# Graph network with expert layers on one core: node chains cut into single operations, applied dense products dealt out among the edge chunks

## The chip, the cores and the metric

The kernel runs on one core of a Trainium2 chip. The metric is the device time of one execution in microseconds (us). The kernel before was timed in three runs: 1120.22, 1118.09 and 1119.1 us, median 1119.1 us.

## The reference

3125 nodes with 256 features, 50,000 edges sorted by destination, all in float32. The features are layer-normed, go through two graph convolutions and are added to the input; then follow a layer norm and eight experts, mixed by a softmax.

```python
for W, b, g, be in ((W1, b1, ln_g1, ln_b1), (W2, b2, ln_g2, ln_b2)):
    h_res = h
    xw = h @ W
    msg = (dis[row] * ew * dis[col])[:, None] * xw[row]
    agg = segment_sum(msg, col, num_segments=N) + (dis * dis)[:, None] * xw
    h = _safe(agg + b)
    h = _safe(_layernorm(h, g, be))
    h = _safe(_safe(jax.nn.relu(h)) + h_res)
...
w = softmax(mean(x) @ Wr + br)
h = relu(bn(x @ W1[e] + b1[e])); h = relu(bn(h @ W2[e] + b2[e])); y = h @ Wo[e] + bo[e]
out = sum over e of w[e] * y[e]
```

Here `dis = rsqrt(segment_sum(ew, col) + 1)`.

## The kernel before, in words

Nodes lie in 25 tiles of 128. Edges lie in 56 groups of 7 chunks of 128. The 35 groups with the highest destinations are worked off edge by edge, from the last to the first: 245 chunks in 35 steps of 7. For a chunk GpSimd (POOL) gathers 128 rows of a table in HBM into one of 14 slots of `ring` (L665), VectorE (DVE) builds a one-hot matrix that holds the weights (L1533), and TensorE (PE) multiplies the two (L1029). After each step DVE adds the sum to `agg` (L1596, `take`). GpSimd may be 14 chunks ahead of PE.

Edges into the first four tiles go another way in layer 1. In steps 0 to 21, among the chunks, 168 dense products (L1049) build the matrix `dense_A` in pieces: ScalarE (ACT) makes the wide one-hots (L795, L797; 7 buffers), DVE the others (L1541), and DVE adds each piece to `dense_A` (L1563); a piece may not be more than two ahead of DVE in PSUM. Then `dense_A` is applied: 100 matmuls for layer 1 (L1059, steps 12 to 25, `APPLY`) and 100 for layer 2 (L1069), these from step 28 on (`EARLY_FROM`) as far as the rows are there, the rest behind the last step (`LATE_TILES`, `LAST_TILES`). Each matmul of float32 shows as two records.

When a block of node tiles has all its edges (`B1`, at step `K1`), its node chain runs. On DVE: `conv`, `clean_conv` (two operations), `block_stats`, `block_rstd`, then, when ACT has normed the rows (L781), `gain_and_shift` (two operations) and `relu_and_residual` (two). PE transposes the rows (L1085), multiplies them by the weights of layer 2 (L1095), ACT scales them into `t2st`, SP stores them in the table of layer 2, and DVE copies them to `agg` (`own_rows`, L1666). What stands where is written out by step and chunk in the code of each engine; every engine works its own list in order.

Layer 2 runs its 245 chunks among the experts of seven blocks (`B2`): `reach(k, e)` says how many chunks are done after expert `e` of block `k`. The node chain of block `k + 1` runs beside block `k`: convolution at expert 1, gain at 4, residual at 5, second norm at 6, transposes at 7. Between the hidden products of an expert and its output products PE does the chunks that `reach` gives it.

Ahead of layer 1 DVE works out places, masks and flags of the groups (L1387 to L1414) and then the degrees (L1446); `dis` comes from them, then the table of layer 1, then the first gather.

## Time and profile before

| | |
|---|---|
| median of three runs | 1119.1 us |
| profiled execution: its time | 1117.52 us |
| profiled execution: its span | 1115.7 us |
| PE busy | 953.7 us (85%) |
| DVE busy | 784.9 us (70%) |
| ACT busy | 607.6 us (54%) |
| POOL busy | 530.2 us (48%) |

The span runs from the first to the last instruction of the profiled execution, which is 1.8 us shorter than its time. Busy shares are means over stages that have different limits; the stages are read from the rows below.

### The profile page before, as it was taken

The page shows a single profiled execution, that of the slowest core. Times are in us where ns is not written, and L with a number is a line of the kernel's source. Part 1 is how long each engine was busy: PE and PEld are TensorE (multiplying, and loading weights), DVE is VectorE, ACT ScalarE, POOL GpSimd, SP SyncE. Part 2 cuts the span into 40 slices and gives each one's busy share as a digit, 9 for nine tenths or more (in the row PEclk, how much of TensorE's full clock was granted, in tenths as well). Part 3 has the DMA queues.
Part 4 walks back from the last instruction along what each step waited for, and adds up shares of the span by engine and source line. Part 5 has one row for each costly group of instructions (what it writes and reads, how often), then busy time and mean ns, then how long its engine had stood idle before and what let it go on. Part 6 is the DMA issues. An engine that isn't in the chain of part 4 may idle for free.

```text
span 1115.7 us, 16047 instructions
## 1 busy us (share of the span) xinstructions
PE 953.7 (85%) x5193; PEld 810.8 (73%) x5193; DVE 784.9 (70%) x2069; ACT 607.6 (54%) x1050; POOL 530.2 (48%) x567
## 2 busy tenths in 40 slices
PE   2960768799899899839779999999999999899898
PEld 1850647586677777728568888888888888787797
DVE  6886688957666776447675787778778787666654
ACT  3635888979682111124455454555555556566565
POOL 7402777776455777146734765566466630000000
PEclk9975999899999989879899998999999999999999
DMA  6207734443235564233313323322322410000000
GB/s 183 79 23 248 224 100 138 121 134 107 83 97 182 169 185 128 71 90 116 100 43 104 95 82 90 101 77 80 120 76 84 139 53 1 18 30 1 20 1 15
DMA packets 65424, 106.15 MB, mean 95 GB/s; under 512 B 10111, under 2 KB 49494, under 8 KB 65342
## 3 DMA queue, kind: packets, MB, share of 16 engines
q0 software_dynamic: 23520, 64.26, 19.7%
q1 hardware_dynamic: 41822, 40.87, 11.3%
q8 instruction: 44, 0.72, 0.3%
q14 instruction: 38, 0.31, 0.1%
HBM read 88.78 MB, written 16.31 MB: 94 GB/s over the span
## 4 chain that ended last, share of the span: by engine, by line
PE 54%; DVE 23%; ACT 10%; issue 6%; DMA 4%; POOL 3%; DVEq 1%; SPq 0%; ACTq 0%; POOLq 0%
PE psH L1145 17%; PE psE L1029 12%; PE psY L1145 8%; PE psY L1049 4%; ACT hid L869 4%; PE psH L1059 4%; PE psY L1069 3%; DMA ring<-table,srcs 3%; POOL ring L665 2%; DVE onehot L1533 2%; PE psN L1095 2%; DVE hid_lo L1778 2%; ACT hid_hi L872 2%; DVE acc L1849 2%; PE psN L1156 1%
## 5 line engine op out<-in xcount | busy, mean ns | idle before, releaser
L665 POOL DMA_INDIRECT ring<-table,srcs x490 | 496.0, 1012 | 348.0 <-PE psE L1029 160.9
L1029 PE MATMUL psE<-ring,onehot 128*128 128x256 f32 x980 | 261.1, 394 | 51.9 <-DMA ring<-table,srcs 49.4
L869 ACT ACTIVATE hid<-psH,hid_b,hid_s 128x512 f32<-128x512 f32 (+2 forms) x224 | 162.9, 727 | 181.9 <-PE psH L1145 160.7
L1029 PEld LDWEIGHTS psE<-ring,onehot 128*128 128x128 f32 x980 | 185.2, 196 | 99.7 <-issue 58.9
L1778 DVE TENSOR_TENSOR hid_lo<-hid,hid_hi 128x512 fp32r<-128x512 f32 (+2 forms) x224 | 140.3, 634 | 147.5 <-ACT hid_hi L872 147.1
L1533 DVE TENSOR_SCALAR onehot<-iota,dm,ew 128x128 f32<-128x128 f32 x490 | 148.2, 355 | 1.5 <-issue 0.5
L1145 PE MATMUL psY<-w_hi,hid_hi 128*128 128x256 f32 x400 | 121.2, 303 | 20.0 <-DVE hid_lo L1778 20.0
L872 ACT ACTIVATE hid_hi<-hid 128x512 fp32r<-128x512 f32 (+2 forms) x224 | 131.2, 586 | 7.1
L1049 PE MATMUL psY<-early_lo,early_hi 128*128 128x100 f32 (+17 forms) x336 | 111.5, 421 | 21.5 <-DVE dense_A L1563 21.5
L1145 PE MATMUL psY<-w_hi,hid_lo 128*128 128x256 f32 x400 | 115.1, 288 | 0.0
L1145 PE MATMUL psY<-w_lo,hid_hi 128*128 128x256 f32 x400 | 115.0, 288 | 0.0
L797 ACT ACTIVATE early_lo<-early_lo,early_hi 128x100 f32<-128x100 f32 (+17 forms) x168 | 102.8, 612 | 5.6
L795 ACT ACTIVATE early_lo<-early_lo,early_hi 128x100 f32<-128x100 f32 (+17 forms) x168 | 85.5, 509 | 34.1 <-PE psY L1049 33.4
L1145 PEld LDWEIGHTS psY<-w_hi,hid_hi 128*128 128x128 f32 x400 | 78.1, 195 | 27.1 <-DVE hid_lo L1778 25.9
L1049 PEld LDWEIGHTS psY<-early_lo,early_hi 128*128 128x128 f32 x336 | 66.4, 204 | 39.4 <-DVE dense_A L1563 29.0
L1145 PE MATMUL psH<-hnT_hi,w_hi 128*128 128x512 f32 (+2 forms) x224 | 86.5, 386 | 4.1 <-ACT hid L869 4.1
L1145 PE MATMUL psH<-hid_hi,w_hi 128*128 128x512 f32 (+2 forms) x224 | 85.8, 383 | 4.8 <-DVE hid_lo L1778 4.8
L1849 DVE SCALAR_TENSOR_TENSOR acc<-psY,gate,acc 128x256 f32<-128x256 f32 x200 | 83.4, 476 | 8.3 <-PE psY L1145 7.0
L1145 PE MATMUL psH<-hnT_lo,w_hi 128*128 128x512 f32 (+2 forms) x224 | 84.0, 375 | 0.0
L1145 PE MATMUL psH<-hnT_hi,w_lo 128*128 128x512 f32 (+2 forms) x224 | 83.9, 374 | 0.0
L1145 PE MATMUL psH<-hid_hi,w_lo 128*128 128x512 f32 (+2 forms) x224 | 83.1, 371 | 0.0
L1145 PE MATMUL psH<-hid_lo,w_hi 128*128 128x512 f32 (+2 forms) x224 | 82.7, 369 | 0.0
(265 smaller groups left out, 1487.8 us busy)
## 6 DMA issues: line engine op xcount, KB each, us to landing
ring<-table,srcs POOLq DMA_INDIRECT x490, 2.8
early_lo<-in_L_ffn_W SPq DMA_DIRECT2D x16, 256.0 KB, 7.7
hn<-in_x SPq DMA_DIRECT2D x6, 512.0 KB, 8.6
normed<-hn SPq DMA_DIRECT2D x6, 512.0 KB, 3.1
table<-agg SPq DMA_DIRECT2D x6, 512.0 KB, 5.2
h_res<-resid SPq DMA_DIRECT2D x5, 512.0 KB, 4.9
h_res<-normed SPq DMA_DIRECT2D x4, 512.0 KB, 5.6
early_lo<-table SPq DMA_DIRECT2D x1, 2048.0 KB, 11.1
```

What stands on the lines that cost most here:

```text
L665: p.indirect_dma_start(ring[:, m % RING, :], None, table[layer], bass.IndirectOffsetOnAxis(ap=srcs[:, col:col + 1], axis=0)).then_inc(s_ga ...
L795: a.activation(oh, iota_d[:, 0:w], ACT.Abs, bias=nkey[:, g, cc:cc + 1]).then_inc(s_dense_abs, 1)
L797: a.activation(oh, oh, ACT.Relu, bias=ewd[:, g, cc:cc + 1], scale=newd[:, g, cc:cc + 1]).then_inc(s_dense_d, 1)
L869: a.activation(hid[:, m, 0:w], psH[:, m, 0:w], ACT.Relu, bias=hid_b[:, l, col:col + 1], scale=hid_s[:, l, col:col + 1]).then_inc(s_hid_fre ...
L872: a.activation(hid_hi[l][:, m, 0:w], hid[:, m, 0:w], ACT.Copy).then_inc(s_hid_hi, 1)
L1029: q.matmul(psE[:, m % 2, 0:D], onehot[:, mc % RING, :], ring[:, mc % RING, :], start=c == 0, stop=c == C - 1).then_inc(s_used, 1)
L1049: q.matmul(psY[:, p % 2, 0:w], one_hot_s[n % NS], one_hot_d[n % ND][:, 0:w], start=c == first, stop=c == first + count - 1).then_inc(s_den ...
L1059: last = q.matmul(psH_f[:, t * D:(t + 1) * D], dense_A[:, j, t * T:(t + 1) * T], t1_copy[j], start=j == 0, stop=j == NT - 1)
L1145: last = q.matmul(ps, lhsT, rhs, start=start and i == 0, stop=stop and i == 2)
L1533: v.tensor_scalar(onehot[:, m % RING, :], iota[:, :], dm[:, col:col + 1], ew[:, col:col + 1], ALU.is_equal, ALU.mult).then_inc(s_oh, 1)
L1778: v.tensor_tensor(hid_lo[l][:, m, 0:w], hid[:, m, 0:w], hid_hi[l][:, m, 0:w].bitcast(F32), ALU.subtract).then_inc(s_hid_lo, 1)
L1849: last = v.scalar_tensor_tensor(acc[par][:, t, :], psY[:, u, (t % 2) * D:(t % 2 + 1) * D], gate[par][:, t, e:e + 1], acc[par][:, t, :], AL ...
```

## The change

Four things are changed.

- In layer 1 the node chain of the first four blocks is cut into single operations, one per chunk, and ACT's norm stands behind chunk 5 and not at the end of the step. Blocks 5, 6 and 7 start at steps 27, 28 and 32 in place of 28, 30 and 33; from block 4 on, transposes, tables, stores and copies of rows come one step earlier.
- PE takes the matmuls of `dense_A` one or two at a time behind each chunk, and not 8 to 12 at the end of a step. Those for layer 2 start at step 27 and take in tiles 7 and 8: 84 stand in steps 27 to 34 (before, 76 in steps 28 to 34), 12 and 4 behind them (before 20 and 4).
- In layer 2 `reach` runs between the numbers of chunks that the next blocks need. Chunks done after each expert, before and after:

```
block 1: 58 70 76 83 90 96 103 110         58 70 75 80 85 91 96 101
block 2: 117 123 130 137 144 150 157 164   106 112 118 124 130 136 142 148
block 3: 170 177 184 191 197 204 211 218   154 161 168 176 184 192 200 208
block 4: 224 231 238 245 245 245 245 245   216 224 226 229 231 234 237 239
block 5: 245 ...                           242 245 ...
```

- On DVE the wide iota, the places and the masks are moved from ahead of the degrees to behind the scaling of the table.

```diff
-K1 = [5, 10, 16, 20, 24, 28, 30, 33, OG]
+K1 = [5, 10, 16, 20, 24, 27, 28, 32, OG]
-EARLY_BLOCKS, EARLY_FROM, EARLY_STEPS = 5, 28, 7
+EARLY_BLOCKS, EARLY_FROM, EARLY_STEPS = 5, 27, 8
-EARLY_TILES += [t for t in range(DT - 1) if t not in EARLY_TILES]
+EARLY_TILES += [t for t in range(DT - 1) if t not in EARLY_TILES] + [7, 8]
...
+    H_STEP = [k + 2 if spread else k + 1 for k, spread in zip(K1, SPREAD)]
...
# reach
-    steps, step = 4 * NE - 6, NE * (k - 1) + e - 1
-    return min(OCH, second[1] + (OCH - second[1]) * step // steps)
+    b = k if e > AT_CONV else k - 1
+    if b >= len(B2) - 2:
+        return OCH
+    here = max(K2[b + 1] * C, FIRST_REACH[-1] + 12 * (AT_CONV + 1))
+    there = K2[b + 2] * C
+    return here + (there - here) * ((e - AT_CONV - 1) % NE + 1) // NE
...
# PE, at the end of each step before, behind each chunk now
-            for t in range(DT):
-                if i in APPLY[t]:
-                    at, n = i - APPLY[t][0], len(APPLY[t])
-                    apply_first(t, at * NT // n, (at + 1) * NT // n)
+                for t in range(DT):
+                    if i in APPLY[t]:
+                        at, n = (i - APPLY[t][0]) * C + c, len(APPLY[t]) * C
+                        apply_first(t, at * NT // n, (at + 1) * NT // n)
+                if EARLY_FROM <= i < EARLY_FROM + EARLY_STEPS:
+                    at, n = (i - EARLY_FROM) * C + c, EARLY_STEPS * C
+                    apply_early(at * len(EARLY) // n, (at + 1) * len(EARLY) // n)
             for b in range(NB1):
-                if i + 1 == min(K1[b] + 3, OG) and K1[b] < OG:
+                if i == min(H_STEP[b], OG - 1) and K1[b] < OG:
                     transpose_h(b)
...
# DVE, behind chunk c of step i
-                    if SPREAD[b] and (i, c) == (K1[b], 1):
-                        clean_conv(n, o)
-                    if SPREAD[b] and (i, c) == (K1[b], 3):
-                        block_stats(n, hc[:, o:o + n, :])
-                    if SPREAD[b] and (i, c) == (K1[b], 5):
-                        block_rstd(n, s_stat, b + 1)
-                    if SPREAD[b] and (i, c) == (K1[b] + 1, 1):
-                        gain_and_shift(0, b)
-                    if SPREAD[b] and (i, c) == (K1[b] + 1, 4):
-                        relu_and_residual(0, b)
+            elif at == 1:
+                find_bad(n, o)
+            elif at == 2:
+                clear_bad(n, o)
+            elif at == 3:
+                block_stats(n, hc[:, o:o + n, :])
+            elif at == 5:
+                block_rstd(n, s_stat, b + 1)
+            elif at == C + 1:
+                gain(0, b)
+            elif at == C + 2:
+                shift(0, b)
+            elif at == C + 3:
+                relu(0, b)
+            elif at == C + 4:
+                residual(0, b)
...
# ACT
+                    if (i, c) == (K1[b], 5 if SPREAD[b] else 3):
+                        norm(0, b)
-                if i + 1 == min(K1[b] + 1, OG):
+                if i + 1 == K1[b] == OG:
                     norm(0, b)
...
# DVE, ahead of the degrees; all of it now stands behind the scaling of the table
-        v.tensor_copy(iota_d[:, 0:NT * WIDTH_MAX], flat(ring)[:, 0:NT * WIDTH_MAX].bitcast(I32)).then_inc(s_iota_d, 1)
-        pre(v.tensor_tensor(r, gmin, low[:, :], ALU.max))
-        pre(v.tensor_copy(gint[:, 0, :], r))
-        pre(v.tensor_scalar(gint[:, 1, :], gint[:, 0, :], 7, None, ALU.arith_shift_right))
-        pre(v.tensor_copy(r, gint[:, 1, :]))
-        pre(v.tensor_scalar(places[:, :], r, float(D), None, ALU.mult))
...
-        for mask in (mask_hi, mask_lo):
-            pre(v.scalar_tensor_tensor(mask[:, :], tile_g, float(DT), mask[:, :], ALU.is_ge, ALU.mult))
-            pre(v.tensor_scalar(mask[:, :], mask[:, :], flag[:, 1:2], None, ALU.mult))
```

On PE at the end of step 16 and the start of step 17: `psE<-ring,onehot` is a chunk, `psY<-early_lo,early_hi` a dense product, `psH<-early_lo,dense_A` a matmul that applies `dense_A`. Before:

```order
L1029 MATMUL psE<-ring,onehot 128x256
L1049 MATMUL psY<-early_lo,early_hi 128x400
L1059 MATMUL psH<-early_lo,dense_A 128x256 x8
L1029 MATMUL psE<-ring,onehot 128x256
L1049 MATMUL psY<-early_lo,early_hi 128x400
```

The same engine and place now:

```order
L1035 MATMUL psE<-ring,onehot 128x256
L1055 MATMUL psY<-early_lo,early_hi 128x400
L1065 MATMUL psH<-early_lo,dense_A 128x256 x2
L1035 MATMUL psE<-ring,onehot 128x256
L1055 MATMUL psY<-early_lo,early_hi 128x400
L1065 MATMUL psH<-early_lo,dense_A 128x256
```

The eight matmuls in a row have become one or two behind each chunk.

On DVE in step 17, the second half of the chain of block 2 (the lines that write `hc`) among one-hots and pieces of `dense_A`. Before:

```order
L1563 TENSOR_TENSOR dense_A<-dense_A,psY 128x25x16
L1646 TENSOR_TENSOR hc<-hc,gvec 128x1024
L1647 TENSOR_TENSOR hc<-hc,gvec 128x1024
L1533 TENSOR_SCALAR onehot<-iota,dm,ew 128x128
L1541 TENSOR_SCALAR early_hi<-iota,early_hi 128x128
L1563 ISA
L1563 TENSOR_TENSOR dense_A<-dense_A,psY 128x25x16
```

The same engine and place now:

```order
L1580 TENSOR_TENSOR dense_A<-dense_A,psY 128x25x16
L1669 TENSOR_TENSOR hc<-hc,gvec 128x1024
L1550 TENSOR_SCALAR onehot<-iota,dm,ew 128x128
L1558 TENSOR_SCALAR early_hi<-iota,early_hi 128x128
L1580 ISA
L1580 TENSOR_TENSOR dense_A<-dense_A,psY 128x25x16
L1673 TENSOR_TENSOR hc<-hc,gvec 128x1024
```

A piece of `dense_A` is now added between the two operations.

On PE at the end of layer 1, from the last step's chunks on; `psN<-ident,hc` and `psH<-ident,hc` are transposes, `<-gW_sb,hT` the table of layer 2, `psY<-agg,dense_A` the matmuls that apply `dense_A` to it. Before:

```order
L1029 MATMUL psE<-ring,onehot 128x256 x7
L1085 MATMUL psN<-ident,hc 128x128 x4
L1095 MATMUL psN<-gW_sb,hT 128x256 x4
L1069 MATMUL psY<-agg,dense_A 128x256 x32
L1085 MATMUL psH<-ident,hc 128x128 x2
L1095 MATMUL psH<-gW_sb,hT 128x256 x2
L1069 MATMUL psY<-agg,dense_A 128x256 x4
```

The same engine and place now:

```order
L1035 MATMUL psE<-ring,onehot 128x256
L1073 MATMUL psY<-agg,dense_A 128x256 x2
L1115 MATMUL psN<-gW_sb,hT 128x256 x4
L1073 MATMUL psY<-agg,dense_A 128x256 x12
L1105 MATMUL psH<-ident,hc 128x128 x2
L1115 MATMUL psH<-gW_sb,hT 128x256 x2
L1073 MATMUL psY<-agg,dense_A 128x256 x4
```

Behind the last chunk stood 36 of these matmuls and the transposes of block 7; now 18 stand there, and the transposes are in step 33.

## Rows read from the trace of the kernel before

**Rows 1.** Waits of PE, 200 to 380 us: total, times, longest
```profile
PE psY L1049 <- DVE dense_A L1563: 13.7, 8, 4.0
```

**Rows 2.** Waits of PE, 380 to 457 us
```profile
PE psE L1029 <- DMA ring<-table,srcs: 7.5, 7, 1.8
```

**Rows 3.** Busy time by stage of layer 1
```profile
core 0: us, PE busy (x) PEld busy (x) DVE busy (x) ACT busy (x) POOL busy (x), PEclk, DMA share, GB/s
102.90:220.90 118.00, 87.40 (x374) 70.49 (x375) 92.36 (x310) 99.14 (x213) 90.51 (x91) 0.89 0.53 162
220.90:351.10 130.20, 121.61 (x476) 89.90 (x475) 86.89 (x264) 97.22 (x163) 75.67 (x78) 0.97 0.36 107
351.10:384.00 32.90, 32.90 (x160) 29.07 (x160) 22.74 (x63) 3.81 (x8) 24.25 (x25) 1.00 0.57 176
384.00:456.90 72.90, 65.39 (x282) 53.84 (x280) 43.39 (x123) 13.18 (x24) 52.64 (x53) 0.93 0.54 163
456.90:485.10 28.20, 22.16 (x90) 18.13 (x90) 11.27 (x33) 3.08 (x7) 0.00 (x0) 0.88 0.17 53
```

**Rows 4.** Timeline of POOL: start, duration, instruction, idle before
```profile
109.56 0.95 POOL L665 DMA_INDIRECT ring<-table,srcs  x1 [0.30 <-issue]
```

**Rows 5.** Chain that ended last, ahead of layer 1: start, duration, work
```profile
75.85 0.42 DVE early_lo L1389
...
77.33 0.23 DVE gnum L1395
...
80.85 0.23 DVE mask_hi L1411
```

**Rows 6.** Timeline of PE, steps 15 to 17
```profile
266.23 0.60 PE L1029 MATMUL psE<-ring,onehot 128*128 128x256 f32 x2
266.66 0.79 PE L1049 MATMUL psY<-early_lo,early_hi 128*128 128x375 f32 x2
...
274.78 1.14 PE L1049 MATMUL psY<-early_lo,early_hi 128*128 128x400 f32 x2 [2.36 <-DVE dense_A L1563]
...
279.45 3.62 PE L1059 MATMUL psH<-early_lo,dense_A 128*128 128x256 f32 x16
...
291.23 0.98 PE L1049 MATMUL psY<-early_lo,early_hi 128*128 128x425 f32 x2 [4.00 <-DVE dense_A L1563]
```

**Rows 7.** Timeline of DVE, step 17
```profile
284.31 0.57 DVE L1563 TENSOR_TENSOR dense_A<-dense_A,psY 128x400 f32 x1 [2.92 <-PE psY L1049]
287.63 1.23 DVE L1646 TENSOR_TENSOR hc<-hc,gvec 128x1024 f32<-128x1024 f32 x1 [2.75 <-ACT hc L781]
```

**Rows 8.** Timeline of ACT, steps 16 and 17
```profile
284.21 0.65 ACT L795 ACTIVATE early_lo<-early_lo,early_hi 128x425 f32<-128x425 f32 x1 [3.13 <-PE psY L1049]
...
285.54 2.06 ACT L781 ACTIVATE hc<-hc,bnmr,brstd 128x256 f32<-128x256 f32 x4
```

**Rows 9.** Timeline of PE, end of layer 1
```profile
460.70 1.12 PE L1085 MATMUL psN<-ident,hc 128*128 128x128 f32 x4 [3.85 <-DVE hc L1654]
462.59 3.75 PE L1095 MATMUL psN<-gW_sb,hT 128*128 128x256 f32 x8 [0.78 <-ACT hT L803]
466.14 14.18 PE L1069 MATMUL psY<-agg,dense_A 128*128 128x256 f32 x64
...
483.09 1.99 PE L1069 MATMUL psY<-agg,dense_A 128*128 128x256 f32 x8 [0.89 <-DVE agg L1666]
```

**Rows 10.** Timeline of DVE, end of layer 1
```profile
457.39 0.47 DVE L1596 SCALAR_TENSOR_TENSOR agg<-psE,mask_hi,agg 128x256 f32 x1
...
470.62 0.43 DVE L1654 SCALAR_TENSOR_TENSOR hc<-hc,h_res 128x256 f32<-128x256 f32 x1
```

**Rows 11.** Timeline of PE in layer 2: blocks 1 and 4, experts 5 to 7
```profile
673.74 0.39 PE L1145 MATMUL psY<-w_hi,hid_hi 128*128 128x256 f32 x1 [0.23 <-DVE hid_lo L1778]
...
948.12 0.39 PE L1145 MATMUL psY<-w_hi,hid_hi 128*128 128x256 f32 x1 [1.61 <-DVE hid_lo L1778]
...
968.40 0.58 PE L1145 MATMUL psY<-w_hi,hid_hi 128*128 128x256 f32 x1 [2.29 <-DVE hid_lo L1778]
```

More of the change, by code:

```diff
@@ L138, in reach @@
         return FIRST_REACH[e]
[L139 to L143 removed]
+    if k == 1 and e <= AT_CONV:
+        return FIRST_REACH[-1] + 12 * (e + 1)
+    b = k if e > AT_CONV else k - 1
[4 more added lines that the diff above has]
+    return here + (there - here) * ((e - AT_CONV - 1) % NE + 1) // NE
 for _k in range(len(B2) - 1):
@@ L1062, in apply_first, with apply_second, apply_early, apply_rest @@
                 last.then_inc(s_apply, 1)
-        def apply_second(tiles):
+        def apply_second(j, t):
+            return q.matmul(psY_f[:, t * D:(t + 1) * D], dense_A[:, j, t * T:(t + 1) * T], agg_t[:, j, :],
+                            start=j == EARLY_TILES[0] and t % 2 == 0,
+                            stop=j == LAST_TILES[-1] and (t % 2 == 1 or t == DT - 1))
+        EARLY = [(j, t) for j in EARLY_TILES for t in range(DT)]
+        def apply_early(first, end):
+            for n in range(first, end):
+                j, t = EARLY[n]
+                if n == 0:
+                    pe.wait_ge(s_dense_take, DG * NPART)
+                if t == 0:
+                    pe.wait_ge(s_own, 1 + [j in range(s, s + w) for s, w in B1].index(True))
+                apply_second(j, t)
+        def apply_rest(tiles):
             for j in tiles:
                 for t in range(DT):
-                    last = q.matmul(psY_f[:, t * D:(t + 1) * D], dense_A[:, j, t * T:(t + 1) * T], agg_t[:, j, :],
-                                    start=j == EARLY_TILES[0] and t % 2 == 0,
-                                    stop=j == LAST_TILES[-1] and (t % 2 == 1 or t == DT - 1))
+                    last = apply_second(j, t)
             return last
@@ L1660, in low_weights, with first_part, spread_chain @@
                             ALU.subtract).then_inc(s_w_lo, 1)
+        def first_part(b):
+            n, o = B1[b][1], SLOT1[b]
+            if B1[b] in DENSE_BLOCKS:
+                nth = DENSE_BLOCKS.index(B1[b]) + 1
+                dense_add(nth, psH_f, B1[b][0], sum(B1[b]))
+                dve.wait_ge(s_dense_add, nth)
+            conv(0, b)
+            if not SPREAD[b]:
+                clean_conv(n, o)
+                block_stats(n, hc[:, o:o + n, :])
+        def spread_chain(b, at):
+            n, o = B1[b][1], SLOT1[b]
+            if at == 0:
+                dve.wait_ge(s_take, K1[b])
+                first_part(b)
+            elif at == 1:
+                find_bad(n, o)
+            elif at == 2:
+                clear_bad(n, o)
+            elif at == 3:
+                block_stats(n, hc[:, o:o + n, :])
+            elif at == 5:
[8 more added lines that the diff above has]
+                residual(0, b)
         def own_rows(b):
@@ L1694, in _ @@
             for b in range(NB1):
[L1695 to L1708 removed]
+                if i + 1 == K1[b] and not SPREAD[b]:
+                    dve.wait_ge(s_take, i + 1)
+                    first_part(b)
             for b in range(NB1 - 1):
[L1710 removed]
+                if i == H_STEP[b] + 2 < OG:
                     dve.wait_ge(s_take, i + 1)
                     own_rows(b)
[L1713 to L1723 removed]
+        block_rstd(B1[-1][1], s_stat, NB1)
+        for b in range(NB1 - 1):
+            if H_STEP[b] + 2 >= OG:
+                own_rows(b)
+        gain(0, NB1 - 1)
+        shift(0, NB1 - 1)
+        relu(0, NB1 - 1)
+        residual(0, NB1 - 1)
         onehots(1, 0, AHEAD)
@@ L1796, in _ @@
         block_rstd(B2[0][1], s_stat, NB1 + 1)
-        gain_and_shift(1, 0)
-        relu_and_residual(1, 0)
+        gain(1, 0)
+        shift(1, 0)
+        relu(1, 0)
+        residual(1, 0)
         start_x1(0)
@@ L1837, in _ @@
                 if node and e == AT_GAIN:
-                    gain_and_shift(1, k + 1)
+                    gain(1, k + 1)
+                    shift(1, k + 1)
                 if node and e == AT_X1:
```

105 lines of the change are left out of this document (49 added, 56 removed).

## Prediction

> **What bounds the kernel now.** I read the busy time by stage first, then the waits of PE, then the timelines of the engines around the longest waits, last the chain ahead of layer 1.
>
> The stages of layer 1 have different bounds [rows 3]. From 102.9 to 220.9 us (steps 0 to 11) POOL starts 91 gathers. One takes 0.95 us and the next starts 0.30 us behind it [rows 4], 1.25 us in all; 91 of them are 114 of the 118 us: the gathers bound this stage. From 220.9 to 351.1 us (steps 12 to 21) 78 gathers are 97.5 of 130.2 us, while PE is busy for 121.6: PE bounds it. Its granted clock is 0.97 on the mean, so it ran at the lower of its two levels for (1 - 0.97) x 2 x 130.2 = 7.8 us and lost half of that, 3.9 us. From 351.1 to 384.0 us PE is busy throughout. From 384.0 to 456.9 us (steps 27 to 34) 53 gathers are 66 and PE 65.4 of 72.9 us: near to both bounds. PE waits there for gathers, 7.5 us in 7 waits [rows 2], at a clock of 0.93, which is 10.2 us at the lower level. From 456.9 to 485.1 us no gather runs and PE works off what is left of `dense_A`, with node work of blocks 7 and 8 between.
>
> In the stage that PE bounds, one wait matters: for DVE to add a piece to `dense_A`, 13.7 us in 8 waits between 200 and 380 us [rows 1]. The two largest are 2.36 and 4.00 us [rows 6], and each has the clock at its lower level behind it. The timelines show how the second comes about. At 279.45 us PE begins the 16 records of eight applied matmuls, 3.5 us. Meanwhile it does no dense product, so ACT stands 3.13 us for a free one-hot buffer, and its norm of block 2 comes behind that, at 285.54 us for 2.06 us [rows 8]. DVE stands 2.92 us for the dense product, then 2.75 us for the norm, and then does gain and shift in one go, 1.23 us each [rows 7]. The piece of `dense_A` behind them is late, and PE waits 4.00 us.
>
> In layer 2 PE is busy without a break in blocks 1 to 3, where 6 or 7 chunks stand ahead of the output products. Blocks 4 and 5 have no chunks left for the experts at which the node chain is heaviest, and PE waits there for `hid_lo`, from 1.61 us at expert 5 of block 4 to 2.29 at expert 7 [rows 11].
>
> **The change part by part.** *Ahead of layer 1.* On the chain six operations from 75.85 to 77.33 us and four more of 0.23 to 0.26 us from 80.85 us (1.06 us with gaps) [rows 5] go behind the scaling of the table. No engine reads what moved before the gathers begin: the cover is the storing of the table, during which DVE's list would otherwise run out. The first gather comes 1.48 + 1.06 = **2.5 us earlier**. If the wide one-hots of ACT, whose key stays where it was, were late for the first dense product, up to 2.5 us of it would be lost at first; the gathers bound the next 12 steps, so PE makes it up.
>
> *Dense stretch.* The applied matmuls, one or two per chunk, no longer keep dense products away for 3.5 us; norm comes a chunk earlier; gain and shift have a piece of `dense_A` between them, the other two operations also. So both causes of the 2.36 and 4.00 us waits go: 6.4 us, and most of the 3.9 us that the clock cost, say 3.4. The sum is 9.8; single operations of over 1.2 us are left on DVE, so I take **9 us**. Bounds: all waits of rows 1 and all that the clock cost, 13.7 + 3.9 = 17.6 us, and, from below, a loss of 3 us, one norm chain in ACT's way at a worse place. What is late next: ACT, busy 97 of 130 us, and the wide one-hots that it makes; 97 us of work in 121 leaves room.
>
> *Cost of the single matmuls.* In a row, 64 records take 14.18 us [rows 9], 0.22 us each, 0.44 a matmul. Where chunks and dense products already alternate, a chunk's two records begin at 266.23 us and the next product at 266.66 [rows 6]: 0.43 us, the same price. So I charge nothing for 184 matmuls that now stand among others (100 in layer 1's apply, 84 for layer 2). The Trainium skill (TensorE: Matmul & The Clock Gate, Single matmul latency) says that a stream of matmuls hides the drain of each and an isolated one can't; by it every interleaved matmul that stands alone would cost more. Its price here, from rows, is the third rival.
>
> *Steps 27 to 34.* PE gets 84 matmuls in place of 64 up to the last chunk: + 20 x 0.44 = 8.8 us. The table of block 4 (8 matmuls, 3.5 us) moves ahead of step 27, the transposes of block 7 come in, 1.1 us. PE's 65.4 us become 71.8, against 72.9 us that the stage lasts. The matmuls now stand between chunks, where PE waited 7.5 us for gathers, and fill these waits. I take **1.5 us lost**; bounds 0 (gathers bound it as before) and 7 (the work comes on top of the waits: 71.8 + 7.5 - 72.9 = 6.4).
>
> *End of layer 1.* Counted from the last chunk, the last matmul of `dense_A` ended 28.2 us later. Now: 2 matmuls 0.9 us and block 7's table 1.8 make 2.7. Then ACT scales the rows and takes the root for block 8, and DVE works out its norm numbers and copies block 7's rows. Before, the end of this table (466.34 us) [rows 9] and the end of block 8's chain (471.05) [rows 10] lay 4.7 us apart, of which five operations at 0.43 us come behind the copy: 2.6 us are left, so 5.3 us. Then 12 matmuls x 0.44 = 5.3: 10.6. PE has stood for 2.6 us; after the 3.85 us wait before, 8 records took 3.75 us in place of 1.8 [rows 9], and the clock of the stage (0.88) gives 6.8 us at the lower level, 3.4 lost. I charge 2.5: 13.1. Block 8's rows are ready: 5.3 + 5 x 0.43 = 7.5 us behind the last chunk. From its transposes to the end it takes what it took, 485.1 - 480.3 = 4.8: 17.9 us. **10.3 us gained**; bounds 12.8 (no loss of clock) and 8. The gathers of layer 2 and the chain of its first block hang on the same instructions, so both move with it.
>
> *Layer 2.* The chunks are the same 245. Passes 1 and 2 lose 9 and 7 of them, 3, 4 and 5 get 6, 4 and 6. Where PE is busy throughout, a chunk costs 0.44 us wherever it stands. In block 4 experts 4 to 7 get 2, 3, 3 and 2, with DVE's one-hots beside them, so I count half of their 4.4 us as filled waits, and 1.3 us in block 5 for three chunks ahead of its first expert. Against that, in block 1 seven chunks just hid the chain: PE still waited 0.23 us at expert 6 [rows 11], and now there are five; 1 us lost. Net **2.5 us gained**; bounds: 9 gained (the three idles and the clock behind them), 4 lost (9 chunks taken from experts 4 to 7 of blocks 1 and 2 x 0.44, none of the idle filled).
>
> Sum: -2.5 - 9 + 1.5 - 10.3 - 2.5 = -22.8 us. Against the profiled execution's 1117.5 us (1.8 us over its span) that is 1094.7; the median of the runs stands 1.6 us above that execution, so 1096.3, rounded to **1096 us**.
>
> **The rivals.** *A: the dense stretch does not get shorter.* The wait is only moved: with the chain cut up DVE is late for more pieces by less, or ACT's one-hots take PE's place as the bound. For it: ACT and DVE are busy 97 and 87 of 130 us. Against: both largest waits have a cause that goes. Gain 0 to 2 in place of 9: 1104 us.
>
> *B: steps 27 to 34 fill up.* SP loads expert weights at the start of this stage, the DMA share is 0.54 and the clock 0.93 [rows 3]. PE, now with 71.8 us of work, never catches up: 6.4 in place of 1.5 lost, and 8 in place of 10.3 gained behind it: 1103.5 us. The Trainium skill (DMA: Bandwidth & Descriptors, Issuing engines are not separate DMA queues) says that transfers of all engines share the same 16 DMA engines, which speaks for the late gathers; the waits of rows 2 agree.
>
> *C, the other side: each of the 184 interleaved matmuls pays its drain.* A chunk's two records last 0.60 us where the next product begins after 0.43 [rows 6]; if these 0.17 us were paid by every matmul, that is 31 us, against 22.8: 1127 us, slower. It decides from 22.8 / 184 = 0.12 us per matmul. Against it: the spacing of 0.43 us where chunk and product alternate.
>
> *D: more than forecast.* The waits of rows 1 and the clock go altogether, the end of layer 1 keeps its clock, block 4 of layer 2 is filled: 17 + 12.8 + 5 + 2.5 = 37 us: 1082.
>
> *E: it doesn't do what it says.* Blocks 5 to 7 start earlier only if their edges are there; the order has them there, so the tail can't stay as it is. If only the prologue's part showed: 1117 us.
>
> **How the numbers follow.** Forecast 66% (1088 to 1103), A 12%, B 10%, D 7%, C 3%, E 2%. The range is 1085 to 1109 us: below it lies part of D, above it C, E, and A with B together. This kernel's runs tell 0.2% (2.2 us) from no change. Forecast, A, B and D are all faster; E is near the same, C slower: faster 0.95, same 0.02, slower 0.03.
>
> **What would show it.** Prologue: the first gather at 100.5 and not 103 us. Dense stretch: steps 12 to 21 last 121 us, the waits for `dense_A` after 220 us sum to under 2 us, and the clock stays at its upper level there. Single matmuls: records of `dense_A` 0.22 us apart from what stands before them. Steps 27 to 34: 73 to 75 us. End: 18 us from the last chunk to the last matmul of `dense_A`. Layer 2: waits at experts 5 to 7 of block 4 down from 1.6 to 2.3 to about 1 us, new ones under 1 us in block 1. The forecast is wrong if the stage from 220.9 us still lasts 128 us or more, or if PE waits 5 us in blocks 1 to 3.

## The result and the profile after

The changed kernel takes 1090.39 us (median of 4 runs, 1088.85 to 1092.18) where the kernel before, beside it, takes 1118.59 us (4 runs, 1114.19 to 1120.22). The ratio is 0.9754, 95% interval 0.9722 to 0.9787: 28.2 us less, of which I had forecast 22.8. Its profiled execution spans 1089.0 us.

I split both profiles at the same points of the program. A stage's length is the distance of its marks, so it doesn't depend on where the span begins. Each is read from one execution of each kernel; how far the same stage lies apart in other runs of the same code is said below.

| stage (us) | before | after | difference | forecast |
|---|---|---|---|---|
| start to the first reduction of the degrees (not changed) | 74.0 | 72.0 | -2.0 | 0 |
| from there to the first gather | 29.0 | 26.4 | -2.6 | -2.5 |
| first gather to first chunk | 6.9 | 7.5 | +0.6 | 0 |
| steps 0 to 11 | 111.0 | 113.4 | +2.4 | 0 |
| steps 12 to 21 | 130.2 | 119.5 | -10.7 | -9 |
| steps 22 to 34 | 105.7 | 104.1 | -1.6 | +1.5 |
| last chunk to last matmul of `dense_A` | 28.2 | 17.1 | -11.1 | -10.3 |
| from there to the end (layer 2) | 630.6 | 629.0 | -1.6 | -2.5 |

The busy time by stage after the change, in the columns of [rows 3] (steps 0 to 11, 12 to 21, 22 to 26, 27 to 34, the end of layer 1):

```profile
105.90:219.30 113.40, 86.79 (x374) 68.63 (x375) 88.58 (x291) 94.27 (x201) 87.81 (x84) 0.93 0.48 145
219.30:338.80 119.50, 117.32 (x476) 88.44 (x475) 84.56 (x257) 97.88 (x162) 77.43 (x79) 1.00 0.39 117
338.80:378.20 39.40, 36.59 (x176) 32.04 (x175) 27.94 (x75) 4.83 (x9) 29.72 (x30) 1.00 0.59 181
378.20:442.90 64.70, 64.66 (x306) 56.77 (x305) 43.72 (x121) 12.87 (x24) 47.80 (x48) 1.00 0.56 171
442.90:460.00 17.10, 13.03 (x51) 10.02 (x49) 8.36 (x28) 2.48 (x6) 0.00 (x0) 0.90 0.22 65
```

In steps 12 to 21 PE has the same matmuls (476 records) and is busy 4.3 us less, most of it since its clock is granted in full (1.00 for 0.97). In steps 27 to 34 it is busy throughout, 64.66 of 64.70 us, where it had waited for gathers. The waits of PE, as in [rows 1], here for steps 12 to 21 alone, then for steps 22 to 34:

```profile
PE psY L1055 <- DVE dense_A L1580: 2.2, 2, 1.2
```

```profile
PE psE L1035 <- DVE onehot L1550: 2.8, 1, 2.8
```

The first was 8.5 us in 5 waits before, between the same marks. The second is new. The timelines of PE and of DVE at step 24 tell what it is:

```profile
365.14 0.60 PE L1065 MATMUL psH<-early_hi,dense_A 128*128 128x256 f32 x2
368.54 0.70 PE L1035 MATMUL psE<-ring,onehot 128*128 128x256 f32 x2 [2.81 <-DVE onehot L1550]
```

```profile
363.22 1.23 DVE L1669 TENSOR_TENSOR hc<-hc,gvec 128x1024 f32<-128x1024 f32 x1 [1.63 <-ACT hc L785]
...
367.00 1.23 DVE L1683 SCALAR_TENSOR_TENSOR hc<-hc,h_res 128x1024 f32<-128x1024 f32 x1
368.15 0.60 DVE L1550 TENSOR_SCALAR onehot<-iota,dm,ew 128x128 f32<-128x128 f32 x2
```

Block 4's chain is not cut up. DVE waits for the norm and then does four operations in one go, and the one-hot comes behind them all, 4.9 us after the first began.

The end of layer 1 on PE, to be read against [rows 9]:

```profile
443.64 1.89 PE L1115 MATMUL psN<-gW_sb,hT 128*128 128x256 f32 x8
448.14 7.13 PE L1073 MATMUL psY<-agg,dense_A 128*128 128x256 f32 x24 [2.61 <-DVE agg L1729]
455.12 0.38 PE L1105 MATMUL psH<-ident,hc 128*128 128x128 f32 x2
456.06 1.10 PE L1115 MATMUL psH<-gW_sb,hT 128*128 128x256 f32 x4 [0.56 <-ACT hT L807]
458.06 1.99 PE L1073 MATMUL psY<-agg,dense_A 128*128 128x256 f32 x8 [0.89 <-DVE agg L1729]
```

The wait of 3.85 us for `hc` is gone. The 2.61 us for the copied rows that I had worked out is there, and 24 records take 7.13 us, about 1.8 more than at full clock.

### The profile page after: what moved, and what is told of

Its sections match the earlier page's. It is cut to its first block, busy times and chain, and to the rows that moved or that the text cites. A ratio compares the mean times of both kernels' runs of the same rounds, so it can differ in the third digit from the quotient of the medians.

```text
span 1089.0 us, 16055 instructions
## 1 busy us (share of the span) xinstructions
PE 941.4 (86%) x5193; PEld 803.0 (74%) x5193; DVE 784.1 (72%) x2069; ACT 607.9 (56%) x1050; POOL 535.6 (49%) x567
## 4 chain that ended last, share of the span: by engine, by line
PE 57%; DVE 22%; ACT 8%; issue 5%; POOL 3%; DMA 3%; DVEq 0%; SPq 0%; ACTq 0%; POOLq 0%
PE psH L1161 18%; PE psE L1035 13%; PE psY L1161 8%; PE psY L1055 6%; PE psY L1073 4%; ACT hid L875 4%; PE psH L1065 3%; POOL ring L669 3%; DVE onehot L1550 2%; DMA ring<-table,srcs 2%; DVE hid_lo L1828 2%; ACT hid_hi L878 2%; PE psN L1115 2%; DVE acc L1902 2%; DVE stats L1622 1%
## 5 line engine op out<-in xcount | busy, mean ns | idle before, releaser
L1035 PE MATMUL psE<-ring,onehot 128*128 128x256 f32 x980 | 268.2, 389 | 46.1 <-DMA ring<-table,srcs 38.0
L1055 PE MATMUL psY<-early_lo,early_hi 128*128 128x100 f32 (+17 forms) x336 | 107.6, 409 | 17.3 <-DVE dense_A L1580 17.2
```

The lines of the kernel that those rows point to most:

```text
L1035: q.matmul(psE[:, m % 2, 0:D], onehot[:, mc % RING, :], ring[:, mc % RING, :], start=c == 0, stop=c == C - 1).then_inc(s_used, 1)
L1055: q.matmul(psY[:, p % 2, 0:w], one_hot_s[n % NS], one_hot_d[n % ND][:, 0:w], start=c == first, stop=c == first + count - 1).then_inc(s_den ...
```

## Experiments

Unless it says otherwise a kernel is the changed one with the edit shown, timed in 5 or 6 runs. "Back" is its median less 1090.4 us. Single runs of one kernel lie up to 8 us apart (`n_chain4`, 1086.06 to 1094.06 us), so a difference under 2 us says nothing by itself and the stages decide.

### The prologue and `reach`, undone one at a time

`u_prologue` puts the ten operations ahead of the degrees again.

```diff
...
+        pre(v.tensor_tensor(r, gmin, low[:, :], ALU.max))
+        pre(v.tensor_copy(gint[:, 0, :], r))
...
-        pre(v.tensor_tensor(r, gmin, low[:, :], ALU.max))
```

> The changed kernel with its ten DVE operations (wide iota, places, masks) put back ahead of the degrees. Theory (the chain to dis and to the first gather gets longer by their length and all later stages hang on the first gather): first gather 2.5 us later, whole kernel 2.5 us slower than the changed one, 1093. Rival (PE's or ACT's start sets the stage, the first 12 steps make it up): under 1 us slower, and steps 0 to 11 shorter by what was lost.

1093.35 us (ratio 0.9774, 0.9747 to 0.9801), 3.0 back. From the degrees to the first gather it takes 29.0 us again in place of 26.4.

`u_reach` takes the old `reach` back.

```diff
-    return here + (there - here) * ((e - AT_CONV - 1) % NE + 1) // NE
+    steps, step = 4 * NE - 6, NE * (k - 1) + e - 1
+    return min(OCH, second[1] + (OCH - second[1]) * step // steps)
```

> The changed kernel with the old numbers of chunks per expert in layer 2. Theory (waits of blocks 4 and 5 are filled by chunks that cost the same anywhere): layer 2 is 1.8 us longer, as the two traces have it, and the waits at experts 5 to 7 of block 4 are back at 1.6, 2.0 and 2.3 us while the wait of 1.5 us at expert 6 of block 1 goes. Rival (the gain in layer 2 is only the clock, which fell after block 1 before and not after the change): no difference beyond 1 us where the clock falls alike.

1091.76 us (0.9760, 0.9735 to 0.9785), 1.4 back; the seven blocks of layer 2, from the first matmul with `Wr` on, take 612.4 us in place of 611.1. The waits came out as expected: 1.61, 1.99 and 2.29 us again at experts 5 to 7 of block 4, and at expert 6 of block 1 0.21 us in place of 1.51. The rival, that the gain is only the clock, is out: behind the tail PE is idle 2.5 us longer than in the changed kernel (56.8 for 54.3 us), and its clock gave 1.3 us of that back. By block, the new `reach` gains 2.8 and 5.6 us in blocks 1 and 2 and loses 3.7, 1.2 and 2.7 in blocks 3 to 5, where the chunks went; in these figures, too, the clock has a part (it costs 3.5 us in blocks 1 and 2 of `u_reach` and 3.4 in blocks 3 and 5 of the changed kernel, and next to nothing there in the other). PE of the changed kernel, the waits ahead of the output products in block 1, block 2 and at experts 5 to 7 of block 4:

```profile
647.40 0.39 PE L1161 MATMUL psY<-w_hi,hid_hi 128*128 128x256 f32 x1 [1.51 <-DVE hid_lo L1828]
...
739.96 0.39 PE L1161 MATMUL psY<-w_hi,hid_hi 128*128 128x256 f32 x1 [0.83 <-DVE hid_lo L1828]
...
920.12 0.39 PE L1161 MATMUL psY<-w_hi,hid_hi 128*128 128x256 f32 x1 [0.80 <-DVE hid_lo L1828]
931.59 0.38 PE L1161 MATMUL psY<-w_hi,hid_hi 128*128 128x256 f32 x1 [1.45 <-DVE hid_lo L1828]
941.16 0.39 PE L1161 MATMUL psY<-w_hi,hid_hi 128*128 128x256 f32 x1 [1.81 <-DVE hid_lo L1828]
```

In block 4 they fell by 0.5 to 0.8 us each from [rows 11], about 1.8 in all; blocks 1 and 2 have new ones.

### The dense stretch: two causes for one wait

`u_lumps` does the operations of a chain in pairs again (`clean_conv`, and the last four), and ACT's norm at the end of the step. `u_first_burst` puts the matmuls of layer 1's apply in a row at the end of a step. `u_both` does both.

```diff
# u_lumps
-            elif at == C + 2:
                 shift(0, b)
-            elif at == C + 3:
-                relu(0, b)
             elif at == C + 4:
+                relu(0, b)
...
# u_first_burst
-                for t in range(DT):
-                    if i in APPLY[t]:
-                        at, n = (i - APPLY[t][0]) * C + c, len(APPLY[t]) * C
+            for t in range(DT):
+                if i in APPLY[t]:
+                    at, n = i - APPLY[t][0], len(APPLY[t])
```

> The changed kernel with the 100 matmuls that apply dense_A to layer 1 again in rows of 8 or 9 at the end of a step, and the node chain of the first four blocks again in pairs of operations with ACT's norm at the end of the step (conv stays behind chunk 0). Theory (rows of matmuls and paired operations made PE wait for pieces of dense_A): steps 12 to 21 last 10 us longer (130 in place of 119.5), with waits of 2 to 4 us and the lower clock behind them; the kernel is 9 to 10 us slower, 1100. Rival (the stage got shorter because the chain starts one chunk later, not by these two): under 3 us.

> The changed kernel with only the node chain of the first four blocks again in pairs of operations, and ACT's norm at the end of the step; the applied matmuls stay dealt out. Theory (each of the two causes by itself costs a part; PE's row of eight matmuls held ACT's norm back, so with the matmuls dealt out the pairs cost little): steps 12 to 21 last 121 to 124 us, steps 0 to 11 110.9 as where both were undone, the kernel 0 to 2 us from the changed one. Rival (the pairs are the cause): steps 12 to 21 over 126 us, kernel 5 us slower.

> The changed kernel with only the 100 matmuls that apply dense_A to layer 1 again in rows of 8 or 9 at the end of a step; the chain stays in single operations. Theory (the row of matmuls is the cause, since it stops the dense products for 3.5 us and ACT and DVE with them): steps 12 to 21 last 125 us or more, steps 0 to 11 113.4 as in the changed kernel, kernel 5 to 7 us slower. Rival (the pairs are the cause): steps 12 to 21 under 122 us.

| | median, ratio (interval) | steps 12 to 21 | waits for `dense_A` there | clock |
|---|---|---|---|---|
| changed | 1090.39, 0.9754 (0.9722 to 0.9787) | 119.5 us | 2.2 us in 2 | 1.00 |
| `u_lumps` | 1092.02, 0.9776 (0.9749 to 0.9803) | 122.4 us | 5.0 us in 3 | 1.00 |
| `u_first_burst` | 1092.38, 0.9778 (0.9751 to 0.9804) | 123.4 us | 4.0 us in 3 | 0.99 |
| `u_both` | 1097.35, 0.9810 (0.9783 to 0.9838) | 129.9 us | 8.1 us in 4 | 0.97 |

Undone together they give the whole stretch back, 10.4 us; alone 2.9 and 3.9. The last 3.6 us show only when both are there: then a wait reaches 4.0 us and the clock falls behind it, as in [rows 6]. The clock costs 3.4 us of the stretch in `u_both`, 1.7 us in `u_first_burst`, at a wait of 2.4 us, and nothing in `u_lumps`: with the matmuls dealt out it is kept, with the chain cut up alone only in part. Which part of `u_lumps` makes its 2.9 us, the pairs or the place of ACT's norm, was not taken apart.

The stretch is the steadiest of all: it takes 119.3 to 119.7 us in all eight kernels that have it as the changed one does. The whole kernel is a different matter. `u_both` is 7.0 us back and not the 9 to 10 that I expected, for one because it takes 2.5 us less in steps 0 to 11; the next part says why. `u_first_burst` missed both of its guesses, 123.4 us lying between the 125 or more of the theory and the 122 of the rival; `u_lumps` came out as its theory has it, but for steps 0 to 11 (112.2 and not 110.9 us).

### Steps 0 to 11: gathers that start in a long DVE operation

These steps got 2.4 us longer, 113.4 for 111.0, though nothing in them had more work. POOL issues without a stall there, and the busy time of its gathers (mean in ns behind the comma), first of before, then changed, then `u_lumps`, says why:

```profile
L665 POOL DMA_INDIRECT ring<-table,srcs x86 | 86.0, 1000 | 26.2 <-issue 21.6 <-PE psE L1029 4.6
```

```profile
L669 POOL DMA_INDIRECT ring<-table,srcs x84 | 89.1, 1060 | 25.6 <-issue 21.6 <-PE psE L1035 4.0
```

```profile
L669 POOL DMA_INDIRECT ring<-table,srcs x87 | 86.6, 995 | 26.5 <-issue 21.3 <-PE psE L1035 5.2
```

A gather took 1.00 us before and 1.06 after. The chains cause it; POOL and DVE at the chain of block 0 in the changed kernel:

```profile
160.25 1.35 POOL L669 DMA_INDIRECT ring<-table,srcs  x1 [0.30 <-issue]
161.90 2.00 POOL L669 DMA_INDIRECT ring<-table,srcs  x1 [0.30 <-issue]
164.21 1.65 POOL L669 DMA_INDIRECT ring<-table,srcs  x1 [0.31 <-issue]
166.17 1.60 POOL L669 DMA_INDIRECT ring<-table,srcs  x1 [0.30 <-issue]
168.07 1.52 POOL L669 DMA_INDIRECT ring<-table,srcs  x1 [0.30 <-issue]
```

```profile
161.87 1.21 DVE L1669 TENSOR_TENSOR hc<-hc,gvec 128x1024 f32<-128x1024 f32 x1
...
163.82 1.22 DVE L1673 TENSOR_TENSOR hc<-hc,gvec 128x1024 f32<-128x1024 f32 x1
...
165.73 1.22 DVE L1677 SCALAR_TENSOR_TENSOR hc<-hc 128x1024 f32<-128x1024 f32 x1
...
167.55 1.23 DVE L1683 SCALAR_TENSOR_TENSOR hc<-hc,h_res 128x1024 f32<-128x1024 f32 x1
```

Each of the four gathers starts while one of these operations runs and ends 0.82 us after it: 163.90 for 163.08, 165.86 for 165.04, and so on. A gather issued next starts 0.30 us later, 1.12 us behind the operation's end, and by then, one chunk further, the next operation has begun. So the single operations catch every gather. In `u_both`, with two operations back to back, the gathers that fall on the first pair started just before or at the end of an operation:

```profile
161.40 0.95 POOL L669 DMA_INDIRECT ring<-table,srcs  x1 [0.30 <-issue]
162.65 0.96 POOL L669 DMA_INDIRECT ring<-table,srcs  x1 [0.30 <-PE psE L1035]
163.91 0.95 POOL L669 DMA_INDIRECT ring<-table,srcs  x1 [0.30 <-issue]
165.17 0.97 POOL L669 DMA_INDIRECT ring<-table,srcs  x1 [0.30 <-issue]
166.44 1.47 POOL L669 DMA_INDIRECT ring<-table,srcs  x1 [0.30 <-issue]
```

One of the five is late, the one that starts inside `relu` (165.88 to 167.10 us), and it ends 0.81 us behind it. These four operations cost the gathers 3.0 us in the one kernel and 0.5 in the other.

The other traces agree. In all 14 together 192 gathers of layer 1 start inside such an operation on 1024 elements of `hc`, and each ends 0.81 to 0.94 us behind it. The first 84 gathers take 84.9 to 86.2 us together in the nine kernels that have single operations and 22 steps of dense products, 83.0 to 83.6 in the three with pairs (before, `u_lumps`, `u_both`). The Trainium skill (SBUF — State Buffer, Who interferes with whom) says that a DVE instruction with two SBUF inputs contends with a GpSimd instruction that reads SBUF; the trace agrees for these operations and the gathers, with the numbers above. The same section reports a `tensor_tensor` that did not stall a DMA issued by GpSimd; here `gain` and `shift` are such operations and held the gathers up, and the measurement decides.

The size is less sure than the mechanism. The stage takes 111.4 (`n_reach`) to 114.2 us (`u_prologue`) in the nine kernels and 110.9 to 112.2 in the three, 113.1 and 111.4 on the mean: 1.7 us rather than 2.4. No run changed only the phase of the two.

### Matmuls for layer 2 in a row

`u_early_burst` does the early matmuls for layer 2 at the end of a step.

```diff
-                if EARLY_FROM <= i < EARLY_FROM + EARLY_STEPS:
-                    at, n = (i - EARLY_FROM) * C + c, EARLY_STEPS * C
+            if EARLY_FROM <= i < EARLY_FROM + EARLY_STEPS:
+                at = i - EARLY_FROM
```

> The changed kernel with only the 84 matmuls that apply dense_A to layer 2 ahead of the last chunks again in rows of 10 or 11 at the end of a step. Theory (the last row then stands behind the last chunk, 9 matmuls or 4 us later, and PE waits for gathers between the rows again): last chunk to last matmul of dense_A 21 us in place of 15.4 to 17.1, steps 27 to 34 3 us longer, kernel 6 to 8 us slower. Rival (gathers set the last chunk whatever PE does between): steps 22 to 34 as long as in the changed kernel, only the 4 us of the tail, kernel 4 us slower.

1090.31 us (0.9757, 0.9731 to 0.9784): no difference, and neither guess (4, or 6 to 8 us slower) came true. Steps 22 to 34 take 105.1 us for 104.1, the tail 16.4 for 17.1, with the clock kept; with the clock kept the changed tail takes 15.4 us, as will be seen below. What dealing these out among the chunks may be worth, 1 us in the tail, does not show in the whole time; what counts is what `u_tail` undoes below, the earlier start of these matmuls and of the last blocks.

### The end of layer 1, in two steps

`u_tail` takes the old start steps back, `u_tail_late` the old place of the chains of blocks 4 to 7 as well.

```diff
# u_tail
-K1 = [5, 10, 16, 20, 24, 27, 28, 32, OG]
-EARLY_BLOCKS, EARLY_FROM, EARLY_STEPS = 5, 27, 8
-EARLY_TILES += [t for t in range(DT - 1) if t not in EARLY_TILES] + [7, 8]
+K1 = [5, 10, 16, 20, 24, 28, 30, 33, OG]
+EARLY_BLOCKS, EARLY_FROM, EARLY_STEPS = 5, 28, 7
+EARLY_TILES += [t for t in range(DT - 1) if t not in EARLY_TILES]
# u_tail_late, beside these
-    H_STEP = [k + 2 if spread else k + 1 for k, spread in zip(K1, SPREAD)]
+    H_STEP = [k + 2 for k in K1]
...
-                    elif (i, c) == (K1[b], 4):
-                        gain(0, b)
+                if i == K1[b] + 1 and not SPREAD[b]:
+                    gain(0, b)
```

> The changed kernel with the old steps for blocks 5 to 7 (28, 30, 33), dense_A applied to layer 2 from step 28 on and without tiles 7 and 8. Theory (work behind the last chunk is what was saved): from the last chunk to the last matmul of dense_A about 26 to 28 us in place of 17.1; steps 27 to 34 a little shorter than 64.8; the kernel 8 to 10 us slower, 1099. Rival (the matmuls moved ahead cost their price there, since PE is busy throughout steps 27 to 34): 4 us slower or less.

> Like u_tail (blocks 5, 6 and 7 start at steps 28, 30 and 33 again, the matmuls for layer 2 at step 28), and the chains of blocks 4 to 7 stand where they stood before too: gain, shift, relu and residual in one go at the end of step K1 + 1, transposes one step later, for block 7 behind the last chunk. Theory: in u_tail the tail was 20.3 us of the 28.2 before, because block 7's chain already stood ahead of the last take; that placement is worth the other 8 us. Expected: last chunk to last matmul of dense_A 27 to 29 us, PE waits 3 to 4 us for hc right behind the last chunk, and the kernel takes about 1103 us, 8 more than u_tail's 1095. Rival: the tail is short because PE has fewer matmuls left and keeps its clock; then the tail stays at 20 to 22 us and the kernel within 2 us of u_tail. Beside this, the wait of PE for a one-hot at step 24 goes, since block 4's chain no longer stands in the middle of a step; by the gathers this brings nothing.

1095.23 us (0.9788, 0.9762 to 0.9813) and 1102.67 us (0.9871, 0.9847 to 0.9896): 4.8 and 12.3 back. `u_tail` missed: I expected a tail of 26 to 28 us, and it takes 20.3, since the edit leaves the chain of block 7 ahead of the last sum. That is what `u_tail_late` undoes. PE behind the last chunk of `u_tail_late`:

```profile
447.77 1.11 PE L1105 MATMUL psN<-ident,hc 128*128 128x128 f32 x4 [2.99 <-DVE hc L1683]
449.66 3.75 PE L1115 MATMUL psN<-gW_sb,hT 128*128 128x256 f32 x8 [0.78 <-ACT hT L807]
456.02 8.90 PE L1073 MATMUL psY<-agg,dense_A 128*128 128x256 f32 x40 [2.61 <-DVE agg L1729]
```

The wait for `hc` is back and with it 3.75 us for eight records, as in [rows 9]; in `u_tail` they take 1.97 us, and of the three waits the one for `hc` is missing. The tail is a ladder: 28.2 us before; 25.8 in `u_tail_late`, where the matmuls dealt out leave 24 behind the last chunk and not 36; 20.3 in `u_tail`, with the chain ahead of the last sum; 17.1 changed, with the transposes and 8 more matmuls ahead of it. The clock is part of each rung: it cost 3.4 us before, 3.4 in `u_tail_late`, nothing in `u_tail` and 1.7 in the changed kernel. The tail of `u_tail_late` is 1.2 us under the 27 us that I expected at least, but the kernel's time is the one expected. The rest of its 7.4 us over `u_tail` lies in steps 22 to 34 (1.6 us) and in layer 2 (0.4).

The tail of the changed kernel comes in two lengths, and steps 22 to 26 with it. Steps 22 to 26, 27 to 34 and the tail of `u_prologue`, whose code is the same there:

```profile
343.60:384.60 41.00, 38.20 (x175) 33.28 (x174) 27.84 (x76) 4.83 (x9) 30.99 (x32) 0.96 0.58 177
384.60:449.20 64.60, 64.60 (x306) 56.74 (x305) 43.38 (x121) 12.85 (x24) 46.96 (x47) 1.00 0.56 169
449.20:464.60 15.40, 11.33 (x51) 8.82 (x49) 8.36 (x28) 2.48 (x6) 0.00 (x0) 1.00 0.23 71
```

Here the clock falls behind the 2.8 us wait at step 24 and not behind the 2.61 us wait of the tail; in the changed kernel it is the other way round. Of the ten kernels with this tail, six lose no clock in it (15.4 us; `u_first_burst`, `u_lumps`, `u_prologue`, `u_reach`, `n_reach`, `n_all`) and four lose 1.7 us (17.1 or 17.0 us; changed, `u_both`, `n_chain4`, `n_dense21`). None loses it at both places, and only `u_first_burst` at neither. From step 22 to the end of the tail it comes to the same: 121.2 us changed, 120.9 to 121.9 in `u_prologue`, `u_reach`, `u_lumps`, `u_both` and `n_reach`, 134.0 before.

### Further on: `reach`, block 4's chain, dense products

`n_reach` gives each expert its number of chunks by a table: more at experts 5 and 6, where PE waits for `hid_lo`, and fewer at experts 2 to 4.

```diff
+SHARE = [[4, 4, 4, 7, 8, 5, 5, 5], [5, 5, 5, 7, 9, 6, 6, 6], [7, 7, 8, 8, 9, 8, 8, 8], [1, 1, 2, 4, 5, 3, 3, 2]]
...
-    return here + (there - here) * ((e - AT_CONV - 1) % NE + 1) // NE
+    return here + sum(SHARE[b - 1][:(e - AT_CONV - 1) % NE + 1])
```

> The changed kernel with the chunks of layer 2 dealt out by the waits read from its trace: fewer at experts 2 to 4 of blocks 1, 2 and 4, where hid_lo is ready 1 to 2.8 us ahead, more at experts 5 and 6, where PE waits 0.8 to 1.5 us. Theory (a chunk at such a place costs nothing until the wait is filled): waits at experts 5 to 7 of blocks 1 to 4, 7.1 us in all, fall to about 4; kernel 2 to 3 us faster than the changed one, 1088. Rival (DVE is what is late there, and the one-hots of the chunks added delay it by as much): within 1 us.

1086.17 us (0.9717, 0.9690 to 0.9744), the fastest measured. The waits at experts 5 to 7 of blocks 1 to 4 fall from 7.1 to 4.2 us, as the theory has it. But layer 2, all that it changes, takes only 0.8 us less (610.3 for 611.1): PE is idle 3.2 us less, and busy 2.4 us longer with the same matmuls, at a clock of 0.98 in blocks 1 and 2, where the changed kernel has 1.00. The time of the profiled executions differs by 2.5 us, of which 2.0 lie in steps 0 to 11 and 1.7 in a tail that kept its clock, with 2.0 lost again in steps 22 to 34, all of the same code. Its interval overlaps the changed kernel's. That it is faster is likely and not shown.

Three kernels start from `n_reach`. `n_chain4` cuts up the chains of blocks 4 to 7, `n_dense21` deals the dense products out over 21 steps, `n_all` does both.

```diff
# n_chain4
                     elif (i, c) == (K1[b], 4):
                         gain(0, b)
+                    elif (i, c) == (K1[b], 5):
                         shift(0, b)
+                    elif (i, c) == (K1[b], 6):
                         relu(0, b)
+                    elif (i, c) == (K1[b] + 1, 0):
                         residual(0, b)
# n_dense21
-DENSE_STEPS = 22
+DENSE_STEPS = 21
```

> n_reach, with the chains of blocks 4 to 7 cut into single operations as well (gain behind chunk 4 of step K1, shift behind 5, relu behind 6, residual behind chunk 0 of the next step). Theory: the new wait of PE of 2.8 us for a one-hot at step 24 comes from block 4's chain in one go on DVE; it goes, and PE reaches the last chunk 1 to 3 us earlier: 1083 to 1085 us, n_reach being 1086.2. Rival: from 340 us on the gathers are issued without a stall, so they set the last chunk wherever PE waits before; steps 22 to 26 get shorter by 2 to 3 us and steps 27 to 34 longer by as much, and the time stays within 1 us of n_reach.

1089.55 us (0.9755, 0.9727 to 0.9784), 3.4 more than `n_reach`. The rival holds in its mechanism, with a cost on top that it did not have. The wait for the one-hot is gone, and PE waits at the same place for the transposes' input:

```profile
370.66 1.09 PE L1107 MATMUL psN<-ident,hc 128*128 128x128 f32 x8 [2.44 <-DVE hc L1685]
```

and the gathers beside the chain are hit as above, five in a row (the first four shown) where `n_reach` has one:

```profile
363.65 1.88 POOL L671 DMA_INDIRECT ring<-table,srcs  x1 [0.30 <-issue]
365.83 1.21 POOL L671 DMA_INDIRECT ring<-table,srcs  x1 [0.30 <-issue]
367.35 1.21 POOL L671 DMA_INDIRECT ring<-table,srcs  x1 [0.30 <-issue]
368.86 1.17 POOL L671 DMA_INDIRECT ring<-table,srcs  x1 [0.30 <-issue]
```

Steps 22 to 34 take 107.3 us, 1.2 more than in `n_reach`: 2.0 less in steps 22 to 26, 3.2 more behind them. Its layer 2, the same code as in `n_reach`, took 3.9 us less in this execution (624.3 us behind the tail for 628.2), PE being busy 571.9 for 577.1 us at a better clock.

> n_reach, with the dense products of dense_A spread over 21 steps and not 22, so that 8 of the 168 leave step 21. Theory: PE bounds steps 12 to 21 while the gathers bound steps 0 to 11, where PE has room; some 80 products in steps 0 to 11 become 90 or so, and PE has 3 to 4 us less to do in steps 12 to 21, so that the gathers may run ahead earlier and the last chunk comes 2 to 4 us earlier: 1082 to 1084 us. Rival: in steps 0 to 11 the wait for dense_A grows (15 us there already), DVE and ACT being the ones who are late, and the time stays at 1086 or gets worse by 1 to 3 us.

1093.9 us (0.9778, 0.9752 to 0.9805): slower than even the rival had it, by 7.7 us over `n_reach`. Steps 12 to 21 shrink by 2.3 us to 117.1, steps 0 to 11 grow by 7.6 to 119.0. PE waits 17.2 us for `dense_A` in steps 0 to 11 (16.0 in `n_reach`), its clock is 0.87 for 0.96, and 89 gathers run in the stage for 84: PE was behind the gathers, so it had no room for more products. A part of the 7.6 us is the clock of this execution, the slowest of its five; in `n_all`, with the same products and a clock of 0.90, the stage takes 116.1 us.

> n_chain4 and n_dense21 together. Theory: both take work or waits from PE ahead of step 27, and the gains add: 1080 to 1083 us. Rival: the gathers set the last chunk already, and the two together bring no more than the better one alone, 1083 to 1087 us.

1092.34 us (0.9778, 0.9753 to 0.9804): the two don't add, and it is no faster than `n_chain4` alone. None of the three beats `n_reach`.

## Why the prediction was right, and where its terms were off

*Ahead of layer 1.* Right: 2.6 us for 2.5, and `u_prologue` gives it back. The first gather came at 98.4 and not 100.5 us because this execution's unchanged beginning was 2.0 us shorter. The 0.6 us more from there to the first chunk are no part of the change: the changed kernels have 6.8 to 7.6 us there.

*Dense stretch.* Mechanism and size right: 10.7 for 9 us, waits down from 8.5 to 2.2 us and no clock loss. The waits give 6.3 us of it and the clock 3.4, close to the 6.4 and 3.4 of my sum. I hadn't said what each of the two causes is worth; the runs show that removing either alone is worth 6.5 to 7.5 us and the second then 3 to 4. Rival A is out. For the whole kernel these two parts are worth 7.0 us (`u_both`) and not 10.4; the gathers of steps 0 to 11 take 2.5 us back.

*Single matmuls.* Right at zero. Chunk, product and applied matmul begin 0.43 us apart in the changed kernel too, and rival C would have left steps 12 to 21 longer:

```profile
281.37 0.59 PE L1055 MATMUL psY<-early_lo,early_hi 128*128 128x250 f32 x2
281.80 0.60 PE L1065 MATMUL psH<-early_lo,dense_A 128*128 128x256 f32 x2
282.23 0.60 PE L1035 MATMUL psE<-ring,onehot 128*128 128x256 f32 x2
```

The Trainium skill (TensorE: Matmul & The Clock Gate, Single matmul latency) has a drain for an isolated matmul. Among others that follow at once, though on other accumulators, the trace shows none.

*Steps 0 to 11.* A term that I lacked. That gathers bound them was right, but I priced a gather at a constant 1.25 us [rows 4] and looked for what a chain cut up does to DVE, ACT and PE only. It lengthened the gathers: +2.4 us in the profiled execution, 1.7 between the means of the kernels with single operations and with pairs.

*Steps 27 to 34.* Mis-sized: 1.5 us lost, 1.6 gained over steps 22 to 34 (the border between the two stages moved: 39.4 and 64.7 us). My 71.8 us of PE work took 65.4 us over as they stood, at a clock of 0.93, which holds (1 - 0.93) x 72.9 = 5.1 us of loss; filled without waits PE kept its clock, and 64.7 us were enough. Two of the 84 matmuls also stand behind the last chunk and were counted there again, 0.9 us. Rival B fell with that; whether transfers get in each other's way there, on which it leaned, no run tested.

The wait at step 24 I had not seen coming. In the changed kernel's trace it costs nothing: gathers, 78 of them at 0.995 + 0.30 us, are 101 of the 104 us, POOL didn't stop for it, and PE begins the last chunk 2.0 us behind the end of its gather, where no kernel has less than 1.9. `n_chain4` can't settle it, having another wait in its place. In `u_prologue`, `u_reach`, `u_lumps` and `n_reach`, where the clock fell behind this wait, PE begins the last chunk 2.9 to 3.5 us behind its gather, and steps 22 to 34 take 105.5 to 106.1 us, about as long as before. So the 1.6 us gained are in part luck, and it is the tail that pays for it.

*End of layer 1.* Right: 11.1 for 10.3 us, step by step too. `u_tail_late` shows that the chain one step earlier and the clock that its wait cost are half of it (5.5 us, of which 3.4 are clock), the matmuls dealt out 2.4, block 7's transposes and the 8 matmuls the rest, 3.2 us, or 4.9 where the clock is kept. My charge of 2.5 us for the clock was 1.7 here and nothing in six other kernels with the same tail (15.4 us, my upper bound of 12.8 gained). What decides which of two waits the clock falls behind stays open. Steps 22 to 34 and the end taken together gained 12.7 us, against a forecast of 8.8.

*Layer 2.* 1.6 for 2.5 us. The waits in block 4 fell less than forecast (0.8 to 1.8 us left, not 1), and one of the new ones was 1.5 us and not under 1. PE is idle 2.0 us less behind the tail, and busy 0.5 us longer.

The sum of the terms was 22.8 and the profiles differ by 26.7 us, of which 2.0 lie ahead of the change. What I had too little of was 1.7 in the dense stretch, 3.1 in steps 22 to 34 and 0.8 at the end, against 3.0 too much ahead of step 12 and 0.9 in layer 2. Errors of both signs, 5.6 and 3.9 us, so that the sum came nearer than its terms: that part is luck.
